# Twelve one-hots without weights on VectorE, and rows of y weighted per slot on GpSimd

## What was changed

All twelve one-hots move to VectorE and lose their weight: four `tensor_tensor` comparisons a step (`marks`), two over four slots and two over two slots (every other one), with the slot values broadcast along the row. The weight goes into y: for each slot GpSimd writes `YR`, the row of y that belongs to it times `RC`, and `times_y` reads `YR` where it read `YT`. The polynomial is evaluated in another order (three lines in u, joined by powers of u squared). `RC` is no longer a ring, and VectorE waits for `yr_ready` ahead of the first `times_y` instead of for `rc_ready` ahead of the first one-hot.

```diff
GRAPH_OF = [0, 0, 0, 0, 0, 0, 1, 1, 1, 1, 1, 1]
+Y_OF = [0, 0, 0, 0, 0, 1, 2, 3, 2, 2, 2, 2]
...
         mask = sb("mask", [N, G, NV - MAIN])
         picked = sb("picked", [N, G, NV - MAIN])
         SV = sb("SV", [N, RING, SLOTS])
-        RC = sb("RC", [N, RING, SLOTS])
+        RC = sb("RC", [N, SLOTS])
         VB = sb("VB", [N, SLOTS, 32])
         usq = sb("usq", [N, SLOTS])
+        usq2 = sb("usq2", [N, SLOTS])
+        lines = sb("lines", [N, 3, SLOTS])
+        YR = sb("YR", [N, RING, SLOTS, C])
         acc = sb("acc", [N, SLOTS])
         live = sb("live", [N, SLOTS])
 
...
                     sp.sem_inc(g_pair_done, 1)
                 sp.nop()
 
-        POOL_HOT = range(8, 12)
-
-        def one_hot(eng, q, keys, value, w):
-
-            return eng.tensor_scalar(OH[:, q, :], keys, value, w, ALU.is_equal, ALU.mult)
-
-        def slot_keys(n, q):
-
-            if q in (MAIN, MAIN + 2):
-                o = G * N + (q - MAIN) // 2 * N
-                return A2K[:, n % RING, o:o + N]
-            return KEY[:, n % KEYS, GRAPH_OF[q], :]
+        def one_hot(eng, q, idx, w):
+
+            return eng.tensor_scalar(OH[:, q, :], iota[:], idx, w, ALU.is_equal, ALU.mult)
 
 
         @block.gpsimd
...
             def step(t, cyc, r):
                 if on(t, "B2"):
 
-                    wait(pool, scat_mm[2], t - 2)
                     c, rr = turn(cyc, r, 2)
                     wait(pool, loadX[rr], c * 16 + 16)
                     wait(pool, s["z_ready"], t - 4)
                     nc.gpsimd.tensor_tensor(pair(XB[:, rr, :]), pair(X[:, rr, :]),
                                             ob2_bc.unsqueeze(1).broadcast_to([N, G, C]), ALU.add).then_inc(s["xb_ready"], 1)
-                    for q in POOL_HOT:
-                        last = one_hot(nc.gpsimd, q, slot_keys(t - 2, q), SV[:, rr, q:q + 1], RC[:, rr, q:q + 1])
-                        if q % PER == PER - 1:
-                            last.then_inc(oh_pool[q // PER], 1)
                 if on(t, "C2"):
                     rr = slot(r, 4)
                     wait(pool, s["v_ready"], t - 3)
...
                     nc.gpsimd.tensor_tensor(usq[:], val, val, ALU.mult)
                     nc.gpsimd.tensor_scalar(live[:], val, 0.0, None, ALU.is_gt)
                     nc.gpsimd.drain()
-                    nc.gpsimd.tensor_scalar(acc[:], usq[:], COS[6], COS[5], ALU.mult, ALU.add)
-                    for k in range(4, -1, -1):
+                    nc.gpsimd.tensor_tensor(usq2[:], usq[:], usq[:], ALU.mult)
+                    for k in range(3):
+                        nc.gpsimd.tensor_scalar(lines[:, k, :], usq[:], COS[2 * k + 1], COS[2 * k], ALU.mult, ALU.add)
+                    nc.gpsimd.drain()
+                    nc.gpsimd.tensor_scalar(acc[:], usq2[:], COS[6], None, ALU.mult)
+                    nc.gpsimd.drain()
+                    for k in (2, 1, 0):
+                        nc.gpsimd.tensor_tensor(acc[:], acc[:], lines[:, k, :], ALU.add)
                         nc.gpsimd.drain()
-                        nc.gpsimd.tensor_tensor(acc[:], acc[:], usq[:], ALU.mult)
-                        nc.gpsimd.drain()
-                        nc.gpsimd.tensor_scalar(acc[:], acc[:], 1.0, COS[k], ALU.mult, ALU.add)
-                    nc.gpsimd.drain()
+                        if k:
+                            nc.gpsimd.tensor_tensor(acc[:], acc[:], usq2[:], ALU.mult)
+                            nc.gpsimd.drain()
                     nc.gpsimd.tensor_tensor(acc[:], acc[:], acc[:], ALU.mult)
                     nc.gpsimd.drain()
-                    nc.gpsimd.tensor_tensor(RC[:, slot(r), :], acc[:], live[:], ALU.mult).then_inc(s["rc_ready"], 1)
+                    nc.gpsimd.tensor_tensor(RC[:], acc[:], live[:], ALU.mult)
+                    nc.gpsimd.drain()
+                    wait(pool, p_ready[2], t - 2)
+                    pool.wait_ge(s["yo_ready"], t + 1)
+                    for q in range(SLOTS):
+                        last = nc.gpsimd.tensor_scalar(YR[:, slot(r), q, :], YT[:, slot(r), Y_OF[q], 0:C], RC[:, q:q + 1], 1.0, ALU.mult, ALU.mult)
+                    last.then_inc(s["yr_ready"], 1)
                     if isinstance(t, int) and t == 0:
                         pool.wait_ge(v_setup, 1)
                     wait(pool, s["agg_mm"], t - 2)
...
             def times_y(t, r, rr, g):
                 v.wait_ge(w_mm[g], t - 1)
                 wait(v, scat_mm[g], t - 2)
-                y = YT[:, rr, :, 0:C]
-                if g != 1:
-                    y = YT[:, rr, g, 0:C].unsqueeze(1).broadcast_to([N, PER, C])
+                y = YR[:, rr, PER * g:PER * g + PER, :]
                 nc.vector.tensor_tensor(P[:, g, :].rearrange("p (t c) -> p t c", t=PER),
                                         Wb[w_bank(r, g)][:].rearrange("p (t c) -> p t c", t=PER), y, ALU.mult).then_inc(p_ready[g], 1)
 
-            def hot(n, rr, q):
-                last = one_hot(nc.vector, q, slot_keys(n, q), SV[:, rr, q:q + 1], RC[:, rr, q:q + 1])
-                if q % PER == PER - 1 or q + 1 in POOL_HOT:
-                    last.then_inc(oh_ready[q // PER], 1)
+            def marks(qs, rr, keys):
+                n = len(qs)
+                return nc.vector.tensor_tensor(OH[:, qs.start:qs.stop:qs.step, :], keys,
+                                               SV[:, rr, qs.start:qs.stop:qs.step].unsqueeze(2).broadcast_to([N, n, N]), ALU.is_equal)
+
+            def hot(n, rr, g):
+                if g == 1:
+                    marks(range(4, 8, 2), rr, KEY[:, n % KEYS])
+                    last = marks(range(5, 8, 2), rr, A2K[:, n % RING, G * N:2 * G * N].rearrange("p (g c) -> p g c", g=G))
+                else:
+                    last = marks(range(PER * g, PER * g + PER), rr, KEY[:, n % KEYS, g // 2, :].unsqueeze(1).broadcast_to([N, PER, N]))
+                last.then_inc(oh_ready[g], 1)
 
             def step(t, cyc, r):
                 a, b2, c1, n1, c2, n2 = (on(t, k) for k in ("A", "B2", "C1", "N1", "C2", "N2"))
...
 
                     v.wait_ge(loadA[rd], c * 32 + 32)
                     wait(v, s["keys_mm"], t - 3)
-                    wait(v, oh_pool[2], t - 3)
                     nc.vector.scalar_tensor_tensor(key, pair(ADJ[:, rd, :]), CUTOFF, pair(ADJ[:, rd, :]),
                                                    ALU.is_lt, ALU.mult).then_inc(s["key_ready"], 1)
 
...
                         last = nc.vector.max(top[:, g, 1:9], key[:, g, :])
                     last.then_inc(s["top8_ready"], 1)
                 if b2:
-                    v.wait_ge(s["rc_ready"], t - 1)
                     wait(v, scat_mm[0], t - 2)
                     hot(t - 2, rb, 0)
                 if n1:
...
                     last = v_stats(Z2, 1)
                 if n1 or n2:
                     last.then_inc(s["st_ready"], 1)
-                if b2:
-                    if a:
-                        v.wait_ge(s["top8_ready"], t + 1)
-                    if n1 or n2:
-                        v.wait_ge(s["st_ready"], t - 3)
-                    hot(t - 2, rb, 1)
-                elif a or n1 or n2:
-                    nc.vector.drain()
-                if a:
+                if a:
+                    v.wait_ge(s["top8_ready"], t + 1)
                     for g in range(G):
                         last = nc.vector.match_replace(KEY2[:, g, :], top[:, g, 1:9], key[:, g, :], -1.0)
                     last.then_inc(s["key2_ready"], 1)
                 if isinstance(t, int) and t == 0:
                     w0_hidden()
+                if n1 or n2:
+                    v.wait_ge(s["st_ready"], t - 3)
                 if n1:
                     last = v_moments(0)
                 if n2:
...
                 if n1 or n2:
                     last.then_inc(s["mv_ready"], 1)
                 if b2:
-                    if a:
-                        v.wait_ge(s["key2_ready"], t + 1)
-                    hot(t - 2, rb, 2)
-                elif a:
-                    nc.vector.drain()
-                if a:
+                    wait(v, scat_mm[1], t - 2)
+                    hot(t - 2, rb, 1)
+                if a:
+                    v.wait_ge(s["key2_ready"], t + 1)
                     for g in range(G):
                         last = nc.vector.max(top[:, g, 9:17], KEY2[:, g, :])
                     last.then_inc(s["top16_ready"], 1)
                 if b2:
-                    hot(t - 2, rb, 3)
+                    v.wait_ge(s["yr_ready"], t - 1)
                     times_y(t, r, rb, 0)
                 if a:
                     v.wait_ge(s["top16_ready"], t + 1)
...
                     v.wait_ge(s["first_ready"], t + 1)
                     nc.vector.tensor_tensor(tab[:, :, 0:NV], first[:], top[:, :, 1:1 + NV], ALU.mult).then_inc(s["tab_ready"], 1)
                 if b2:
-                    wait(v, scat_mm[1], t - 2)
-                    hot(t - 2, rb, 4)
+                    wait(v, scat_mm[2], t - 2)
```

(15 more changed lines are left out.)

## The computation

```python
# layer 0: continuous-filter convolution over the distances d = adj
f    = exp(coeff * (d[..., None] - offsets) ** 2)             # 20 radial functions
rcut = 0.5 * (cos(d * pi / 5.0) + 1.0) * (d < 5.0)            # cutoff weight
y    = x @ w_in2f
W    = (ssp(f @ fw1 + fb1) @ fw2 + fb2) * rcut[..., None]
agg  = einsum('bjf,bijf->bif', y, W)                          # sum over neighbours j
x    = layernorm(x + ssp(agg @ ow1 + ob1) @ ow2 + ob2)
# layer 1: adjacency normalised by its row sums
agg  = einsum('bnm,bmf->bnf', adj / adj.sum(-1, keepdims=True), x)
out  = agg @ W1.T + b1
x    = layernorm(x + where(out >= 0, out, 0.01 * out))
```

## The kernel as it stood

| | |
|---|---|
| time, median of 3 runs | 446.4 us (445.71 to 446.64) |
| the profiled execution: its own time, its span | 446.64 us, 444.8 us |
| PE busy | 384.3 us (86%) |
| DVE busy | 393.5 us (88%) |
| ACT busy | 320.5 us (72%) |
| POOL busy | 278.8 us (63%) |
| granted TensorE clock, mean | 0.966 |

### One profiled run, no edit

The page is one execution under the profiler, slowest core; times in us unless marked ns, Lnnn a source line. Parts: engine busy times, 40 slices in busy tenths (PEclk is TensorE's granted clock), DMA queues, the critical chain, the costliest instruction groups (busy, mean ns, idle before and its releaser), DMA issues.

```text
span 444.8 us, 11290 instructions
## 1 busy us (share of the span) xinstructions
PE 384.3 (86%) x3022; PEld 340.6 (77%) x3054; DVE 393.5 (88%) x1773; ACT 320.5 (72%) x811; POOL 278.8 (63%) x710
## 2 busy tenths in 40 slices
PE   3589999899999999999999999999899998998832
PEld 2368888888888888888888888888788888887821
DVE  5858899999999999999999999999999999997632
ACT  2455777778778877778778787777788777887442
POOL 0375746766776666667766766767666667677500
PEclk9869999999999999999999999999999999999965
DMA  5110012221112122111112212111112212100000
GB/s 172 48 48 14 2 49 60 60 62 45 31 47 62 60 61 60 60 62 31 31 60 62 60 60 61 61 51 28 44 60 61 60 62 72 38 25 24 14 13 26
DMA packets 23537, 22.33 MB, mean 50 GB/s; under 512 B 2608, under 2 KB 23344, under 8 KB 23472
## 3 DMA queue, kind: packets, MB, share of 16 engines
q1 hardware_dynamic: 23472, 21.58, 16.3%
HBM read 17.38 MB, written 4.19 MB: 49 GB/s over the span
## 4 chain that ended last, share of the span: by engine, by line
POOLq 32%; issue 30%; POOL 29%; PE 4%; DVE 1%; ACT 1%; DMA 1%; DVEq 0%; SPq 0%; ACTq 0%
POOL OH L332 22%; POOLq L376 9%; POOLq L374 8%; POOLq L388 5%; POOLq L371 5%; POOLq L378 2%; POOL XB L355 2%; POOLq L380 2%; POOL RC L381 2%; POOL live L370 2%; PE AG L921 1%; PE H L921 1%; POOL usq L369 1%; PE Wb L921 1%; PE M L921 1%
## 5 line engine op out<-in xcount | busy, mean ns | idle before, releaser
L921 PE MATMUL AG<-OH,P 128*128 128x128 f32 x768 | 109.3, 279 | 5.7 <-POOL OH L332 5.7
L921 PEld LDWEIGHTS Wb<-packed,S 128*128 128x128 f32 x768 | 102.0, 193 | 3.4
L921 PE MATMUL Wb<-packed,S 128*128 128x128 f32 x768 | 101.9, 276 | 1.8 <-issue 0.2
L332 POOL TENSOR_SCALAR OH<-KEY,SV,RC 128x128 f32<-128x128 f32 x128 | 103.3, 816 | 0.0
L921 PEld LDWEIGHTS AG<-OH,P 128*128 128x128 f32 x768 | 95.7, 192 | 7.0 <-issue 6.9
L332 DVE TENSOR_SCALAR OH<-KEY,SV,RC 128x128 f32<-128x128 f32 x192 | 71.1, 372 | 3.5 <-DVE st L565 0.5
L671 DVE TENSOR_TENSOR P<-Wb,YT 128x512 f32<-128x512 f32 x96 | 65.4, 681 | 5.6 <-PE Wb L921 5.5
L365 POOL TENSOR_TENSOR Z<-V,X 128x256 f32<-128x256 f32 x32 | 23.2, 725 | 67.3 <-DVE V L592 67.3
L377 POOL TENSOR_SCALAR acc<-acc 128x12 f32<-128x12 f32 x160 | 34.3, 214 | 25.7 <-issue 25.7
L375 POOL TENSOR_TENSOR acc<-acc,usq 128x12 f32<-128x12 f32 x160 | 35.0, 219 | 24.2 <-issue 1.1
L516 ACT ACTIVATE S<-E 128x1536 f32<-128x1536 f32 x32 | 47.5, 1485 | 0.0
(11 more groups left out here) (128 smaller groups left out, 912.2 us busy)
## 6 DMA issues: line engine op xcount, KB each, us to landing
ADJ<-in_adjT SPq DMA_DIRECT2D x32, 128.0 KB, 2.1
XT<-in_xT SPq DMA_DIRECT2D x32, 128.0 KB, 2.6
X<-in_x SPq DMA_DIRECT2D x32, 128.0 KB, 2.2
ADN<-in_adj SPq DMA_DIRECT2D x32, 128.0 KB, 2.3
result<-OUT SPq DMA_DIRECT2D x32, 128.0 KB, 2.1
packed<-in_weights SPq DMA_DIRECT2D x1, 256.0 KB, 2.9
rows<-in_biases SPq DMA_DIRECT2D x1, 192.0 KB, 3.5
packed<-in_weights SPq DMA_DIRECT2D x1, 140.0 KB, 2.2
```

The costliest lines, as they stand in the source:

```text
L332: return eng.tensor_scalar(OH[:, q, :], keys, value, w, ALU.is_equal, ALU.mult)
L921: return nc.tensor.matmul(o, w, m, start=start, stop=stop)
```

## Measured

The kernel now needs 2.4% more time.

The changed kernel takes 457.1 us (median of 4 runs, 455.6 to 457.9) against 446.2 us for the kernel before, measured with it: a ratio of 1.024, 95% interval 1.021 to 1.027. It is slower by 11 us. The profiled execution took 455.64 us, its span is 453.9 us, and the mean granted TensorE clock is 0.966, as before.

What follows compares the result with a forecast made beforehand. The prediction took a loop of VectorE and TensorE to bound the kernel, with GpSimd outside it. A net 0.25 us more in each of 32 steps, 8 us, gave 454.5 us, with 8 in 10 between 436 and 482.

Steps and rivals of the forecast that it cites:

- the loop of VectorE and TensorE: Whole step: TensorE idles 0.71 us until VectorE's count, VectorE's next work waits for TensorE's layer outputs; step 12.61 us.
- the first comparison runs into GpSimd's Z2: Ahead of the count: a 0.68 us comparison with two SBUF inputs probably runs only after Z2, ending some 0.6 us later.
- the comparisons save VectorE time only where it then waits for TensorE: VectorE: one-hots of 2.9 us become comparisons of 2.2; gain falls behind the count, mostly where VectorE waits for TensorE.
- SEL gains because GpSimd's sums move away from it: VectorE's SEL, behind the count: GpSimd's sums move away from the SEL operations, counted as a gain without its own size.
- a multiplication on GpSimd takes 0.4 us: GpSimd's twelve new multiplications over 128 elements: estimated 0.4 us each; at 0.8 us, the bad tail, about 550 us.
- the size of GpSimd's round: GpSimd's own work per step: from about 10.8 us to about 11.7 us, which still fits the step.
- the polynomial, which was to give back 0.6 us: GpSimd's polynomial: its work was to shrink by perhaps 0.6 us a step, besides 3.3 us for four one-hots.
- The net of 0.25 us a step: Whole step: losses ahead of the count less gains elsewhere make each of 32 steps 0.25 us longer, 8 us in all.

## Afterwards

### Why the prediction was right in its size, and what it missed

The forecast was 454.5 us, slower, between 436 and 482; it is 457.1 us. The names first: U is the scaling of layer 1 that opens VectorE's step, the count (cnt) is VectorE's count of the overflows, for which TensorE waits, SEL are VectorE's selection matrices behind it, and the gather is TensorE's matmul that reads SEL. Z2 waits for V, a result of VectorE; M0 is a small operation of VectorE at the head of the step.

The main cause is the loop of VectorE and TensorE. In 20 of 27 full steps GpSimd still idles ahead of Z2. The most frequent of these takes 12.94 us instead of 12.61, GpSimd idles 0.56 us in it, and VectorE reaches the count 6.10 us behind U instead of 5.73: the first comparison runs into GpSimd's Z2 (0.46 us more), M0 into GpSimd's XB (0.20 us more), and other places give 0.29 us back. With GpSimd making four of its twelve multiplications the step is still 12.74 us and the kernel takes 448.0 us. A second limit stands close behind: GpSimd's own round, 12.4 us in the steps of 12.94 and about 12.7 us where GpSimd never waits. It held the step when two comparisons were taken out of VectorE's stretch (454.4 us). With that move and four multiplications together the kernel takes 428.8 us, with the rows of eight slots left out of the computation.

- That VectorE's work ahead of the gather and TensorE's behind it form the loop that sets the step: right for most steps. From the gather to the next U both traces have 4.29 us, and the stretch from U to the gather grew by 0.32 us, as the mean step did (0.33).
- That the comparisons save VectorE time only where it then waits for TensorE: right. VectorE's busy time fell by 7.6 us, its waits for TensorE's layer outputs ahead of its sum Z rose from 6.9 to 16.8 us, and the kernel became slower.
- That the first comparison runs into GpSimd's Z2 and ends 0.6 us later: right in kind, 0.46 us more by the traces. With VectorE's layer statistics put in front of it, it took 0.68 us instead of 1.04.
- That SEL gains because GpSimd's sums move away from it: right, 1.00 to 0.73 us from start to start. Where they move to was not asked: XB now overlaps M0, which grew from 0.20 to 0.40 us in such steps, and the multiplications overlap SEL, which takes 0.53 us without them.
- That a multiplication on GpSimd takes 0.4 us: right, 0.39 us.
- The step that failed is the size of GpSimd's round, "about 11.7 us, which still fits": it is 12.4 us in the changed kernel's steps of 12.94 us and 12.7 us where it never waits. Of the 1.0 us missing to 12.7, 0.6 are the polynomial, which was to give back 0.6 us: from its first product to the first operation behind it it takes 5.16 us for 5.13. GpSimd idles 0.24 us ahead of the multiplications, and its small operations run into VectorE's comparisons. Beside the second comparison one addition over 12 elements takes 0.67 us instead of 0.21, and in most steps of the changed kernel the first product takes 0.66 instead of 0.20 us. Another 0.4 us are Z2, which takes 1.17 us for 0.73 when it begins behind the start of VectorE's first comparison. The twelve multiplications, 4.7 us in a row, are as forecast (4.8). So GpSimd came near to being a limit, and it hid the gain of a better place for the comparisons: that move is worth 2.7 us with twelve multiplications, and 19 us with four (448.0 to 428.8 us).
- The net of 0.25 us a step was 0.33; the ends of the run add 0.2 us (2.0 less at the start, 2.2 more at the end). That the sum came so near is partly luck: two terms that it did not have, M0 behind XB (+0.20 us) and the moved wait for the statistics (-0.19 us), cancel.

The collisions have one form in these traces: where a sum over 256 elements on GpSimd (0.73 us) meets M0 or the first comparison, they end one behind the other, and the one that began later is the longer. Not every operation of VectorE collides: in the changed kernel U and MAX8 overlap XB and Z2 and keep their 0.61 and 0.47 us. The Trainium skill, SBUF — State Buffer, "Who interferes with whom", says that a VectorE instruction with two SBUF inputs, or in a 2-port mode, and a GpSimd instruction that reads SBUF exclude each other, and that the order of issue decides which one waits. The traces agree: the comparison took 1.04 us behind Z2 and 0.68 us alone, and Z2 took 1.17 us behind the comparison and 0.73 us alone.

What stays open: no run had the whole computation with both limits lowered. The 448.0 and 428.8 us leave out the rows of eight slots.

### What to carry to other kernels

An engine that idles 1.8 us in a 12.6 us step is 1.8 us from being the bottleneck: add up its new round with its small dependent operations and its collisions before work is moved onto it. Where two limits stand close together, taking away one shows less than its worth (2.7 and 9.1 us here) and taking away both shows the size (28 us), so both are to be tested together before one is called harmless. Work that moves to a fuller place in program order can cost its whole length there, whatever it saves in busy time: with GpSimd relieved, the two comparisons of 0.64 us ahead of the count were worth 0.68 us a step.

### What the runs showed of the hardware

On GpSimd a comparison with a multiplication over 128x128 elements took 816 ns, and two multiplications over as many 392 ns, so the size alone does not set its time. The two differ in the operation, and in one factor per row that the comparison reads from memory and the multiplication has as a constant; no run separates these. VectorE's `tensor_scalar` over 256 elements (M0) took 281 to 295 ns in all 32 steps before and between 280 and 827 ns after, with the same work; in a usual step its 0.48 us lie beside GpSimd's XB, and with GpSimd at four multiplications it is back at 0.28:

```profile
L709 DVE TENSOR_SCALAR M<-ADJ x32: 280/476/827, 3.9 to 394.5; 128x256 f32<-128x256 f32 x32
```

The columns are shortest, median and longest in ns, and the first and last start in us.
